# Two fused attention layers: values product in column halves, first passes a step ahead, biased steps ordered by tiling

**Trace summary.** One profiled execution on the slowest core, in us unless ns is written; L12 is line 12 of the kernel. 1 busy time (PEld: TensorE's weight loads), 2 busy tenths in 40 slices (PEclk: granted clock), 3 DMA queues, 4 the chain that ended last, 5 costly groups with the idle time before them and its releaser, 6 DMA issues.

```text
span 1106.8 us, 17580 instructions; the slowest of 8 cores (1083.5 to 1106.8 us)
## 1 busy us (share of the span) xinstructions
PE 1008.4 (91%) x6615; PEld 300.5 (27%) x6615; DVE 723.8 (65%) x1902; ACT 625.8 (57%) x823; POOL 284.8 (26%) x326
## 2 busy tenths in 40 slices
PE   2889989998998989988898899999999999999998
PEld 1222222122322222222232334432332222222222
DVE  4967788578867688678776557756675766555100
ACT  1166575577755678558666663145444555555564
POOL 4101143263632446346212111235410001000000
PEclk9589899589977799789988789999998999999999
DMA  4000053010000100001006023404444455442220
GB/s 129 0 1 1 2 123 72 10 26 18 19 10 10 25 19 18 15 18 31 17 1 153 1 35 83 82 22 103 103 103 103 102 116 126 109 111 52 54 59 7
DMA packets 24300, 57.80 MB, mean 52 GB/s; under 512 B 7576, under 2 KB 7920, under 8 KB 24088
## 3 DMA queue, kind: packets, MB, share of 16 engines
q1 hardware_dynamic: 16888, 48.74, 19.3%
q0 software_dynamic: 7328, 7.94, 3.0%
HBM read 55.31 MB, written 1.32 MB: 51 GB/s over the span
## 4 chain that ended last, share of the span: by engine, by line
PE 78%; DVE 14%; issue 3%; ACT 3%; DMA 1%; POOL 0%; SPq 0%; DVEq 0%; ACTq 0%; POOLq 0%
PE P L897 20%; PE P L879 12%; PE P L819 10%; DVE maxes L1301 8%; PE P L920 7%; PE P L831 6%; PE P L860 5%; PE P L892 3%; PE P L980 3%; PE P L864 2%; PE P L838 2%; DVE junk L1324 2%; PE P L957 1%; PE P L1000 1%; ACT q_two L1183 1%
## 5 line engine op out<-in xcount | busy, mean ns | idle before, releaser
L1156 ACT ACTIVATE probs<-P 128x896 f32<-128x896 f32 (+1 forms) x560 | 483.7, 878 | 226.1 <-PE P L879 136.7
L1301 DVE TENSOR_REDUCE maxes<-P 128x1 f32<-128x392 f32 (+1 forms) x800 | 408.2, 558 | 126.6 <-PE P L819 123.3
L1324 DVE CUSTOM_DVE_ANT_1 junk<-P,mstage 112x392 bf16<-112x392 f32 x448 | 232.1, 563 | 121.7 <-PE P L831 117.8
L897 PE MATMUL P<-probs,vals 128*17 128x448 f32 (+1 forms) x2240 | 276.3, 567 | 0.1
L819 PE MATMUL P<-keys,q_stack 24*128 24x392 f16 (+1 forms) x800 | 205.9, 371 | 36.6 <-DVE maxes L1301 28.2
L879 PE MATMUL P<-bstage,flip 112*56 112x336 f16 (+1 forms) x896 | 147.9, 392 | 0.0
L819 PEld LDWEIGHTS P<-keys,q_stack 24*128 24x128 f16 (+1 forms) x800 | 54.6, 93 | 317.4 <-DVE maxes L1301 192.2
L864 PE MATMUL P<-q_two,keys 25*128 25x448 f16 x672 | 128.1, 395 | 9.2 <-ACT q_two L1183 8.5
L831 PE MATMUL P<-keys,q_stack 48*112 48x392 f16 x448 | 93.5, 376 | 8.2 <-DVE maxes L1324 4.7
L1165 ACT ACTIVATE projected<-P,biases 128x448 f32<-128x448 f32 (+2 forms) x72 | 44.8, 623 | 80.8 <-PE P L920 79.9
L860 PE MATMUL P<-q_two,keys 49*128 49x336 f16 (+1 forms) x448 | 77.7, 337 | 0.0
(11 more groups left out here) (150 smaller groups left out, 828.1 us busy)
## 6 DMA issues: line engine op xcount, KB each, us to landing
mstage<-t_bf SPq DMA_DIRECT2D x64, 343.0 KB
bstage<-t_hi SPq DMA_DIRECT2D x16, 686.0 KB
bstage<-t_lo SPq DMA_DIRECT2D x16, 686.0 KB
rwide<-d_rden POOLq DMA_DIRECT2D x11, 224.0 KB, 4.9
sums<-d_rden POOLq DMA_DIRECT2D x11, 224.0 KB, 4.8
wg<-in_wg POOLq DMA_DIRECT2D x6, 386.0 KB, 5.2
src<-in_x SPq DMA_DIRECT2D x1, 1568.0 KB, 11.1
mstage<-in_mixes SPq DMA_DIRECT2D x1, 512.0 KB, 11.8
```

The source lines that it names most:

```text
L897: last = mm(P[32 * h:32 * h + HD + 1, PV, 0:unit.width], table[:, kt, h, :], probs[:, REAL[s] % 3, h, 0:unit.width], start=kt == 0, stop=k ...
L1156: A(probs[:, n % 3, 2 * p:2 * p + 2, 0:w], P[:, 2 * p:2 * p + 2, 0:w], ACT.Exp).then_inc(exp_done, 1)
L1301: V.tensor_reduce(out=maxes0[0:size, unit.i % 2, t, HALVES[r], c:c + 1], in_=P[0:size, bank_of(job), 0:HALF], op=ALU.max, axis=AX.X).then_ ...
L1324: V.tensor_tensor_reduce(out=junk[:, PLAN.nth[job] % 3, 0:KC].rearrange("q (n a) -> q n a", n=W), in0=P[0:QT, bank_of(job), 0:KC].rearrang ...
```

**Timings so far.**

| What | us |
|---|---|
| Device time, median of 3 (lowest to highest) | 1108.03 (1104.35 to 1110.38) |
| Profiled execution, its own time | 1108.62 |
| Span of the profile, slowest core (all cores) | 1106.8 (1083.5 to 1106.8) |
| TensorE busy | 1008.4 (91%) |
| VectorE busy | 723.8 (65%) |
| ScalarE busy | 625.8 (57%) |
| Chain that ended last | TensorE 78%, VectorE 14%, ScalarE 3%, issue 3% |

**Task.**

```python
# layer 1, x: (2, 128, 56, 56)
px = avg_pool_3x3_s2(x)                                   # 28 x 28
qt = conv1x1(x, w_qs, b_qs).reshape(B * N_HEAD, D_K, N)
kt = conv1x1(px, w_qs, b_qs).reshape(B * N_HEAD, D_K, N2)
vt = conv1x1(px, w_vs, b_vs).reshape(B * N_HEAD, D_V, N2)
pi = softmax(einsum('md,bd->bm', mix_w, qt.mean(axis=2)), axis=1)
attn = softmax(einsum('bnd,bdk->bnk', q, k2) / temperature, axis=2)
attn = (attn * pi).reshape(B * N_HEAD, m, N, N2).sum(1)
x = conv1x1(einsum('bnk,bvk->bnv', attn, vt), w_out) * inv * bn_gamma + bn_beta + x
# layer 2
xn = (x - mean) / sqrt(var + EPS) * gamma
q, k, v = split(einsum('oc,bcn->bon', w_qkv, xn), 3)
sim = einsum('bhdi,bhdj->bhij', q, k) * scale + bias      # bias from an MLP of relative positions
out = einsum('bhij,bhdj->bhdi', stable_softmax(sim), v)
x = einsum('oc,bcn->bon', w_out, out) + x
```

**Modification.** In layer 1 the first passes of a unit, the projection of its queries and the turn of its maxima come one step earlier (AHEAD = 1, and the program begins one step earlier, PRE = 15). A function `weave` gives the order of a step for all engines: first-pass tiles 0 and 1 of the step's singles, scores of the first half, values, tiles 2 and 3, scores of the second half, the rest, then jobs, the turn of maxima last. In steps without a job ahead of that turn, and where the values are not of the left-over keys, the values product is done in two column halves, one behind tiles 0 and 1 with their scores, one behind tiles 2 and 3 with theirs. In layer 2 a step becomes: first pass "a", all four score matmuls, all eight bias matmuls, jobs "a", first pass "b", jobs "b", values of the step before; before, it was scores and biases of one half, first pass "a", scores and biases of the other, jobs, one first pass, values, the rest. ScalarE and VectorE follow the same order in layer 1.

```diff
-PRE, POST = 14, 14
+PRE, POST = 15, 14
+AHEAD = 1
...
+def weave(s, singles, doubles, jobs):
+    inside = step_at(s) is not None
+    left, jobs = list(doubles), list(jobs)
+    turn = []
+    if not singles and left:
+        turn.append(left.pop(0))
+    v = [("v",)] if 2 <= s < END0 + 2 else []
+    a, b = [("s", 0)] * inside, [("s", 1)] * inside
+    c = singles
+    late = [j for j in jobs if j[1][0] == "s"]
+    jobs = [j for j in jobs if j[1][0] != "s"]
+    whole = not v or jobs or is_rest(*STEPS[s - 2])
+    va, vb = (v, []) if whole else ([("v", 0, 2)], [("v", 1, 2)])
+    turn += c[0:2] + a + va + c[2:4] + b + vb + c[4:]
+    return turn + left + jobs + late
...
+        self.turns = {s: self.turn(s) for s in range(-PRE, LAST + POST) if not biased_at(s)}
...
+        if not unit.biased:
+            first, end = first - AHEAD, end - AHEAD
...
-            at = self.start(i - 1) - (4 if unit.biased else 6) + (i == 0)
+            at = self.start(i - 1) - (4 if unit.biased else 6 + AHEAD) + (i == 0)
...
-                put(BASE[i] - 1, "b", "s", i, 0)
+                put(BASE[i] - 1 - AHEAD, "b", "s", i, 0)
...
+    def turn(self, s):
+        groups = self.pairs[s, "a"] + self.pairs[s, "b"]
+        singles = [("c", g, r) for g in groups if not g[0].biased for r in range(4)]
+        doubles = [("p", g) for g in groups if g[0].biased]
+        jobs = [("j", job) for job in self.jobs[s, "a"] + self.jobs[s, "b"]]
+        return weave(s, singles, doubles, jobs)
...
-            def values(s):
+            def values(s, part=0, parts=1):
                 unit, kt = STEPS[s]
-                pe.wait_ge(exp_done, EXPS[REAL[s] + 1])
-                if kt == 0:
+                if part == 0:
+                    pe.wait_ge(exp_done, EXPS[REAL[s] + 1])
+                width = unit.width // parts
+                own = slice(part * width, (part + 1) * width)
+                if kt == 0 and part == 0:
                     pe.wait_ge(vals_made, PLAN.last("v", lambda j: j[1] == unit.group))
                     if unit.i:
                         pe.wait_ge(sums_made, unit.i)
                 if is_rest(unit, kt):
-                    mm(P[:, PV, 0:QB], vals_rest[unit.group % 2][:, :, :].rearrange("k h d -> k (h d)"),
-                       probs[0:4 * REST, REAL[s] % 3, 0, :], start=False, stop=True, skip_group_check=True).then_inc(pv_done, 1)
+                    last = mm(P[:, PV, own], vals_rest[unit.group % 2][:, :, :].rearrange("k h d -> k (h d)"),
+                              probs[0:4 * REST, REAL[s] % 3, 0, own], start=False, stop=True, skip_group_check=True)
+                    if part + 1 == parts:
+                        last.then_inc(pv_done, 1)
                     return
                 table = vals[unit.group % 2] if unit.biased else vals0[unit.group % 2]
                 for h in range(4):
-                    last = mm(P[32 * h:32 * h + HD + 1, PV, 0:unit.width], table[:, kt, h, :],
-                              probs[:, REAL[s] % 3, h, 0:unit.width],
-                              start=kt == 0, stop=kt == unit.tiles - 1, skip_group_check=True)
-                last.then_inc(pv_done, 1)
+                    last = mm(P[32 * h:32 * h + HD + 1, PV, own], table[:, kt, h, :],
+                              probs[:, REAL[s] % 3, h, own],
+                              start=kt == 0 and part == 0, stop=kt == unit.tiles - 1, skip_group_check=True)
+                if part + 1 == parts:
+                    last.then_inc(pv_done, 1)
...
                 if biased_at(s):
-                    scores(s, 0)
-                    biases(s, 0)
                     for pair in PLAN.pairs[s, "a"]:
                         first_pass1(*pair)
+                    scores(s, 0)
+                    for pair in PLAN.pairs[s, "b"][:0]:
+                        first_pass1(*pair)
                     scores(s, 1)
+                    biases(s, 0)
                     biases(s, 1)
                     beside(s, "a")
-                    for pair in PLAN.pairs[s, "b"][:1]:
+                    for pair in PLAN.pairs[s, "b"]:
                         first_pass1(*pair)
+                    beside(s, "b")
                     if s > BASE[FIRST1]:
                         values(s - 1)
-                    for pair in PLAN.pairs[s, "b"][1:]:
-                        first_pass1(*pair)
-                    beside(s, "b")
-                else:
-
-
-                    inside, groups = step_at(s) is not None, [g for w in "ab" for g in PLAN.pairs[s, w]]
-                    own = groups[:1] if groups and not groups[0][0].biased else []
-                    for g in groups[:1 - len(own)]:
-                        first_pass1(*g)
-                        if idles(s):
-                            keep_warm(WARM_PAIR)
-                    for g in own:
-                        first_pass0(*g, 0)
-                    if inside:
-                        scores(s, 0)
-                    for g in own:
-                        first_pass0(*g, 1)
-                    if 2 <= s < END0 + 2:
-                        values(s - 2)
-                    for g in own:
-                        first_pass0(*g, 2)
-                    if inside:
-                        scores(s, 1)
-                    for g in own:
-                        first_pass0(*g, 3)
-                    for g in groups[1:]:
-                        if g[0].biased:
-                            first_pass1(*g)
+                else:
+                    for what in PLAN.turns[s]:
+                        if what[0] == "c":
+                            first_pass0(*what[1], what[2])
+                        elif what[0] == "p":
+                            first_pass1(*what[1])
                             if idles(s):
                                 keep_warm(WARM_PAIR)
+                        elif what[0] == "s":
+                            scores(s, what[1])
+                        elif what[0] == "v":
+                            values(s - 2, *what[1:])
                         else:
-                            for r in range(4):
-                                first_pass0(*g, r)
-                    beside(s, "a")
-                    beside(s, "b")
+                            if idles(s):
+                                keep_warm(WARM_JOB)
+                            serve(what[1])
...
+            def take_sums(s):
+                for j in at_stage("copied", s):
+                    act.wait_ge(pv_done, REAL[end_of(j)])
+                    if SUMS0 <= j < FIRST1:
+                        act.wait_ge(scaled_made, j - SUMS0 + 1)
+                    elif j == FIRST1 + 1:
+                        act.wait_ge(yproj, FIRST1)
+                    elif j >= FIRST1 + 2:
+                        act.wait_ge(scaled_made, j - 1)
+                    A(sums_of(j)[:, 0:UNITS[j].width], P[:, PV, 0:UNITS[j].width], ACT.Copy).then_inc(sums_made, 1)
             for s in range(-PRE, LAST + POST):
-                for p, w in enumerate("ab"):
-
-                    sums_first = biased_at(s)
-                    if step_at(s) and not sums_first:
+                if biased_at(s):
+                    for p, w in enumerate("ab"):
+                        if p == 0:
+                            take_sums(s)
                         exponentials(s, p)
-                    for j in at_stage("copied", s) if p == 0 else []:
-                        act.wait_ge(pv_done, REAL[end_of(j)])
-                        if SUMS0 <= j < FIRST1:
-                            act.wait_ge(scaled_made, j - SUMS0 + 1)
-                        elif j == FIRST1 + 1:
-                            act.wait_ge(yproj, FIRST1)
-                        elif j >= FIRST1 + 2:
-                            act.wait_ge(scaled_made, j - 1)
-                        A(sums_of(j)[:, 0:UNITS[j].width], P[:, PV, 0:UNITS[j].width], ACT.Copy).then_inc(sums_made, 1)
-                    if sums_first:
-                        exponentials(s, p)
-                    beside(s, w)
+                        for job in PLAN.jobs[s, w]:
+                            serve(job)
+                else:
+                    sums_from = ("s", 0) if step_at(s) else None
+                    if sums_from is None:
+                        take_sums(s)
+                    for what in PLAN.turns[s]:
+                        if what[0] == "s":
+                            exponentials(s, what[1])
+                        elif what[0] == "j":
+                            serve(what[1])
+                        if what == sums_from:
+                            take_sums(s)
                 if s == 1:
                     residual()
...
-                for w in "ab":
-                    for group in PLAN.pairs[s, w]:
-                        (first_pass1 if group[0].biased else first_pass0)(*group)
-                    settle(len(PLAN.order))
-                    beside(s, w)
+                if biased_at(s):
```

(100 more changed lines are left out.)

**Effect.** The kernel now needs 5.4% less time.

| | before | after |
|---|---|---|
| Device time, median of 4 (lowest to highest), us | 1109.2 (1104.35 to 1115.52) | 1051.6 (1046.82 to 1053.39) |
| Layer 1, first to last scores matmul, median of 8 cores, us | 610.5 | 557.5 |
| of it at half of TensorE's clock, us | 152 | 73 |
| Between the layers, us | 57.0 | 57.0 |
| Layer 2, first scores matmul to the end, us | 378.1 | 372.0 |

The ratio is 0.9462, with a 95% interval of 0.942 to 0.9505: 57.6 us less, where 26 were forecast. 53 us of it lie in layer 1, 6 in layer 2. Where a ratio is given, slow executions (one die over 1% longer at a lower granted clock, or over 1.5% above the kernel's fastest) are left out of it; the medians keep them. The time at half clock is read from the records of the granted clock, which knows the levels 1.0 (2.4 GHz) and 0.5 (1.2 GHz) here.

The account below looks back on a forecast made before the run. Layer 1 was taken to alternate between VectorE's row maxima and TensorE, layer 2 to be bound by TensorE, 97% busy. From 1108 us, minus 21 for layer 2 and minus 5 for layer 1 gave 1082 us, range 1060 to 1105.

Parts of the forecast that it names:

- minus 5 us for layer 1: Layer 1: halved values, less two more turns of tiling, and maxima turned a step earlier were estimated to save 5 us.
- four maxima of 1.98 us: Layer 1, plain steps: 2.14 us against VectorE's 1.98, so halved values can win 0.1 us in half of 196 steps.
- 98.2 us of VectorE waiting for tiles: Layer 1: VectorE's waits for first-pass tiles, cited beside the estimate of minus 5 us.
- 8.3 us of waits for the turned maxima: Layer 1: only this much of TensorE's waits is for the turned maxima, which the change brings a step earlier.
- the clock, for which plus or minus 15 us was allowed: Layer 1 estimate: the clock, 0.84 here, was called uncertain either way by 15 us.
- minus 21 us forecast: Layer 2: 84 steps save about 25 us, the last unit loses 0 to 5 us; together minus 21.
- The plain step did as forecast: Layer 2: a plain 448-wide step, 3.28 us before, saves about 0.25 us.
- A turn of tiling: Layer 2: the new order drops one turn after biases (0.27 us) and one ahead of them (0.1), giving about 2.9 us.
- The loop from the biases through ScalarE's two exponentials: Layer 2, plain step: biases, two exponentials of 0.92 us, next second-half scores, next biases close a loop of 3.03 us.
- the last unit: Layer 2, 336 wide without first passes: steps of about 2.4 us, loop as long, a loss of 0 to 5 us.
- The way to a slower time: Bunched exponentials leave TensorE waiting, halved values add turns of tiling in layer 1 at lowered clock: 1118 us; slower 0.09.

**Why the time fell by 58 us and the prediction of 26 us missed it.**

**The main cause.** The time fell in layer 1, from 610.5 to 557.5 us, for two reasons. First, the values product in column halves: whole, it kept TensorE from the first-pass tiles for 0.88 us, which the ring of three banks did not bridge for VectorE; halved, 0.50 us. VectorE's waits for tiles in layer 1 went from 118 to 78 us (mean of the cores). With the step ahead in place, taking the halves away made the kernel 40 us slower (1091.6 against 1051.6 us). Second, the first passes of a unit and the turn of its maxima one step earlier: with both put back the kernel took 1072.14 us, 20.5 us more, and with that turn alone put back 1082.06 us, 30 us more, so the step ahead needs the early turn. The new order of tiles by itself, with neither, was a loss: 1127.67 us, 20 us over the kernel before (1108.01).

**How much of it is clock.** In layer 1 the time at half clock fell from 152 to 73 us. Between the cores of one kernel, which differ in little but the clock, layer 1 grows by 0.26 to 0.40 us for each us at half clock (0.36 before, 0.32 after). At 0.35, 79 us give 28 of the 53. For the work at full clock, 15 of the 28 units ran at full clock on some core both before and after, and took 0.77 us less each in the mean, from 1.8 us less to 0.1 more (four plain neighbours went from 67.07 to 63.67 us); over 28 units that is some 21. Taken on top of the new order, the halves act mostly on the work (68.18 to 63.23 us for four plain units), the step ahead on the clock (four plain units stay at 68.17 us; 70 and 65 us less at half clock, in kernels without and with halves). This split is an estimate from traces, not tried by holding the clock.

**The step of the prediction that failed most: minus 5 us for layer 1.** Layer 1 gave 53. The prediction set the plain step of 2.14 us against four maxima of 1.98 us and concluded that halved values could win 0.1 us in half the steps. That floor was misread: the 1.98 us are the length of a row with the last maximum's whole time in it, while maxima start 0.47 us apart (nine in a row without a gap take 4.33 us after the change, the last one's whole 0.55 included), 1.88 us for four. The plain step went to just that, 0.26 us less; over the 84 steps that have the halves this is 22 us (an estimate), in place of 10 less some turns of tiling. VectorE also stood in other steps than plain ones: 52 of the 118 us fell in a unit's second and third step. The prediction had at hand 98.2 us of VectorE waiting for tiles on the slowest core, and took nothing from it; 69.1 us were left after, in a stretch of the same length. It also read the 8.3 us of waits for the turned maxima as the worth of the early turn. Bringing 7.1 us of such waits back cost 30 us, with 59 us more at half clock (132 instead of 73). And the clock, for which plus or minus 15 us was allowed and nothing put into the sum, gave some 28.

**Layer 2: minus 21 us forecast, minus 6 measured.** The plain step did as forecast, 3.28 to 3.05 us, 0.23 us less against about 0.25, but by luck: two wrong sizes cancelled. And in the mean of the first three units' 84 steps only 0.11 us was won, 9.5 us in all where 25 were forecast.

- A turn of tiling (TensorE goes from matmuls that use one cut of its array to matmuls that use another) was sized at 0.27 us after the biases, so that TensorE's own work in a plain step should have shrunk to about 2.9 us. Starts of single matmuls show about 0.1: in the step after, scores follow scores by 0.19 us and the biases follow scores by 0.28; the last pair of biases holds the engine 0.36 us, a pair inside the row of eight 0.24 to 0.27. The 0.65 us for four bias matmuls had been split wrongly into two waves of 0.19 and a turn of 0.27. TensorE's work in the plain step is 3.05 us: 1.19 for the biases, 0.47 for the scores, 0.52 for two pairs of tiles and 0.87 for the values. The Trainium skill says, on its page TensorEngine Tiling (Array Packing), under Key Properties, that changing the tiling mode drains TensorE, and that different tiles can work in parallel. The trace agrees with both: a turn costs about 0.1 us, and in layer 1 two tiles and two scores on different rows start within 0.01 us.
- What the order won was partly given back. In the first three units, on core 0, biases cost 9.6 us less and scores 7.3 less, but first passes 7.7 us more: both groups of a step's second half now come without the values between them, and the tiles wait for VectorE. Weight loads of the first pass in layer 2, behind VectorE's maxima, core 0, first before, then after:

```profile
PEld P L831 <- DVE maxes L1324: 40.1, 74, 1.0
```

```profile
PEld P L873 <- DVE maxes L1366: 76.7, 124, 1.0
```

- The loop from the biases through ScalarE's two exponentials to the next scores was put at 3.03 us and taken as what ends a plain step. It doesn't: in a plain step after the change, from 860.35 to 863.40 us, the second exponential ends at 863.53 us, and the next scores of the second half, at 863.81 us, follow the pair ahead of them by their usual 0.19 us. Two exponentials take 1.73 us, not two times 0.92, and their results are awaited by a weight load for 0.07 us. By these figures the loop is about 2.9 us (0.77 to the first exponential, 1.73, some 0.1 to the scores and 0.28 to the biases, an estimate), and TensorE's 3.05 us rule.
- In the last unit, where a loss of 0 to 5 us was forecast, it was 3.2 us (64.2 to 67.4 us from its first scores to those of its last step, core 0). Of this, 1.1 us lie in the last 23 steps (51.4 to 52.5 us), where the loop does close; 1.9 us are in the third step, which holds a job of the normalisation and ran in part at half clock after the change (5.84 us instead of 3.94 on core 0; 4.66 us on core 1, where the clock stayed up). A later step in the timeline after, core 0:

```profile
1005.66 1.35 ACT L1188 ACTIVATE probs<-P 128x672 f32<-128x672 f32 x2 [0.88 <-PE P L921]
...
1006.59 0.32 PE L902 MATMUL P<-q_two,keys 49*128 49x336 f16 x2
...
1007.07 0.32 PE L902 MATMUL P<-q_two,keys 49*128 49x336 f16 x2 [0.16 <-ACT probs L1188]
```

The scores of the second half (1007.07) come only when the second exponential, which began behind the first, has ended (1005.66 and 1.35 us more), 0.48 us after those of the first half. With the old order of layer 2 put back, the kernel took 1058.83 us instead of 1051.6, and layer 2 377.9 instead of 372.0.

**The way to a slower time** that was named, bunched exponentials and more turns of tiling in layer 1, is there but small: bunching cost 1.1 us in the last unit, and a values product in halves holds TensorE 1.01 us at full clock where the whole one held it 0.88, some 11 us over 84 steps (an estimate), far less than the halves won.

**What stays open:** why the clock falls where it falls. Adding matmuls in the waits ahead of a unit, in the kernel before, made layer 1 spend 174 us at half clock instead of 152 and the kernel 1.5% slower. So plain filling isn't what the earlier turn does. Falls of the clock that begin in a unit's last step number 34 on the 8 cores before, none after the change and 22 with the turn put back, but 17 in the change with scores between the tiles, which spent 86 us at half clock, close to the 73 of the whole change: their count alone doesn't set the time either. A longer ring, the other way to carry VectorE over a whole product, was not tried.

**What to carry to other kernels.**

Where one engine feeds another through a short ring of buffers, look for the longest piece of other work that the feeder does between two deliveries, and cut that piece, even if it costs more instructions; moving deliveries together without cutting it can lose more than was won. The total of a wait in the list of waits is no measure of what moving its cause is worth: putting 7 us of waits back cost 30 us here, and with whole products a step ahead that removed 3 us of them won 36, most of it, by the estimate above, through the clock. A row of several instructions is longer than their pace: take the floor of an engine from start to start. Read the cost of a change of tiling from the starts of single matmuls inside and at the end of a row, not from the length of one group.

**What the runs showed of the hardware.**

- Between the cores of one run, layer 1 is longer by 0.26 to 0.40 us for each us that TensorE spends at half clock. The fourth unit of layer 1 took 24.4 us on core 0, in part at half clock, and 18.6 on core 1 of the same run of the kernel before.
- Matmuls added in TensorE's waits did not raise the clock: 152 us at half clock in layer 1 became 174, and the kernel was 1.5% slower.
- Halving the columns of the 128 by 17 values product costs 0.06 us a half: four heads side by side take 0.20 us for the first of two passes at 224 columns and 0.39 at 448, and for the last pass, with the turn, 0.30 and 0.49, from start to start at full clock.
